# Second weights loaded in another row order, and the first expert step reordered on four engines

### What does this kernel compute?

```python
scores = xf @ Wr.T
top_vals, top_idx = jax.lax.top_k(scores, TOPK)
gates = jax.nn.softmax(top_vals, axis=-1)
G = jnp.zeros((N, K), xf.dtype).at[jnp.arange(N)[:, None], top_idx].set(gates)
h = jnp.einsum('nd,krd->nkr', xf, A)
out = jnp.einsum('nkr,kdr->nd', h * G[:, :, None], B)
...
x = x + _L0_xattn_ref(_layernorm(x, axis=-1), ctx_4096, ...)
x = x + _L0_ffn_ref(_layernorm(x, axis=-1), L0_ffn_A, L0_ffn_B, L0_ffn_Wr)
```

### Which lines change?

Row `j*128 + p` of the turned second weights is loaded into partition `p`, in place of row `8*p + j`; the parts are then written to `(j p)` without steps, where they were written to `(p j)` in steps of eight numbers. The first of the eight jobs is moved ahead on TensorE (behind `hidden(0)` of step 0), ScalarE and VectorE. The variance of batch 3 is moved from step 0 to step 1 on TensorE, VectorE and GpSimd: `average(3)` now stands behind `hidden(0)` of step 1. GpSimd's step 1 does `hidden_lo(0)` first, and has both `invert_blocks(3)` and `invert_blocks(4)`.

```diff
--- before.py
+++ after.py
@@ -334,7 +334,7 @@
             if n < A_JOBS:
                 k, c = (0, EXPERTS + (n - 1) * P) if n < 3 else ((n - 3) // 3 + 1, (n - 3) % 3 * P)
                 return ra[k][i][:, :, c:c + P]
-            return wb[i][n - A_JOBS][:, :].rearrange("q (p j) -> q j p", j=NCH)
+            return wb[i][n - A_JOBS][:, :].rearrange("q (j p) -> q j p", j=NCH)
 
         def raw_count(n):
 
@@ -349,7 +349,7 @@
                 src = A.rearrange("k r d -> (k r) d")[(n - 1) * P:n * P, :]
             else:
                 dst = dst.rearrange("p (j c) -> p j c", j=NCH)
-                src = b_dram.rearrange("(p j) c -> p j c", j=NCH)[:, :, (n - A_JOBS) * P:(n - A_JOBS + 1) * P]
+                src = b_dram.rearrange("(j p) c -> p j c", j=NCH)[:, :, (n - A_JOBS) * P:(n - A_JOBS + 1) * P]
             eng.dma_start(dst, src).then_inc(raw_loaded[RAW_SLOT[n]], 16)
 
         def sums_at(u):
@@ -544,11 +544,18 @@
                                    ALU.subtract).then_inc(h_lo_ready, 1)
 
             def mix_step(t, par, tri):
+                if isinstance(t, int) and t == 1:
+                    pool.wait_ge(o_stored[1], 16 * BATCHES // 2)
+                    hidden_lo(0)
+                    invert_rows(2)
+                    invert_blocks(3)
+                    scale_blocks(3)
+                    rows_lo(2)
+                    invert_blocks(4)
+                    return
                 if due(t, 1):
                     invert_rows(t + 1)
                 if due(t, -1):
-                    if isinstance(t, int) and t == 1:
-                        pool.wait_ge(o_stored[1], 16 * BATCHES // 2)
                     hidden_lo(t - 1)
                 if isinstance(t, int) and t == 0:
                     invert_blocks(2)
@@ -556,7 +563,7 @@
                     scale_blocks(t + 2)
                 if due(t, 1):
                     rows_lo(t + 1)
-                if due(t, 3):
+                if due(t, 3) and not (isinstance(t, int) and t == 0):
                     invert_blocks(t + 3)
 
             def step(s, par, edge):
@@ -728,12 +735,13 @@
                     hidden_hi(t - 1)
                 if isinstance(t, int) and t == 0:
                     square_rows(2)
+                    weight_hi(A_JOBS)
                 if due(t, 0):
                     gate_exps(t)
                 if due(t, 1):
                     norm_rows(t + 1, (tri + 1) % 3)
                 if isinstance(t, int) and t == 0:
-                    for n in range(A_JOBS, A_JOBS + 4):
+                    for n in range(A_JOBS + 1, A_JOBS + 4):
                         weight_hi(n)
                     rows_hi(1)
                     for n in range(A_JOBS + 4, WEIGHT_JOBS):
@@ -1054,6 +1062,8 @@
                     residual(b, p, (tri + 1) % 3)
                 if isinstance(t, int) and t == 0:
                     sum_squares(2)
+                if isinstance(t, int) and t == 1:
+                    variance(3)
                 if due(t, 0):
                     top_scores(t)
                 if due(t, 1):
@@ -1063,6 +1073,7 @@
                     gate_hidden(t, 0)
                 if isinstance(t, int) and t == 0:
                     variance(2)
+                    weight_lo(A_JOBS)
                 if due(t, 1):
                     turn_rows(b)
                 if due(t, 0):
@@ -1070,13 +1081,14 @@
                     gate_hidden(t, 2)
                     turn_hidden(t)
                 if isinstance(t, int) and t == 0:
-                    for n in range(A_JOBS, WEIGHT_JOBS):
+                    for n in range(A_JOBS + 1, WEIGHT_JOBS):
                         weight_lo(n)
                 if due(t, 2):
                     turn_back(v, par)
                 if due(t, 3):
                     block_rows(u, p)
                     sum_squares(u)
+                if due(t, 3) and not (isinstance(t, int) and t == 0):
                     variance(u)
 
             def last_step(par):
@@ -1352,12 +1364,16 @@
                     pe.wait_ge(x_lo_ready, t + 1)
                     wait_for(pe, h_gated, 3 * t)
                     hidden(0)
+                    if isinstance(t, int) and t == 0:
+                        turn_b(A_JOBS)
+                    if isinstance(t, int) and t == 1:
+                        average(3)
                     hidden(1)
                     if isinstance(t, int) and t == 0:
                         average(2)
                     hidden(2)
                 if isinstance(t, int) and t == 0:
-                    for n in range(A_JOBS, WEIGHT_JOBS):
+                    for n in range(A_JOBS + 1, WEIGHT_JOBS):
                         turn_b(n)
                 if due(t, -1):
                     pe.wait_ge(h_lo_ready, t)
```

### What does the profiler show before the change?

The page is one execution under the profiler, slowest core; times in us unless marked ns, Lnnn a source line. Parts: engine busy times, 40 slices in busy tenths (PEclk is TensorE's granted clock), DMA queues, the critical chain, the costliest instruction groups (busy, mean ns, idle before and its releaser), DMA issues.

```text
span 1885.9 us, 28175 instructions
## 1 busy us (share of the span) xinstructions
PE 1812.2 (96%) x9820; PEld 1559.3 (83%) x9820; DVE 1494.7 (79%) x1983; ACT 1044.4 (55%) x1267; POOL 1138.7 (60%) x552
## 2 busy tenths in 40 slices
PE   5999999999999999999999987999999999999998
PEld 4788788788878878888887776999999999999997
DVE  6988888888888888888888976777777777777751
ACT  3878787887878788787878753222222222222210
POOL 3757666675766667576666744555555555555541
PEclk9999999999999999999999988999999999999999
DMA  4112122221212222121222353444444444444431
GB/s 129 49 59 84 59 73 68 70 60 58 83 58 72 70 70 61 58 83 58 72 70 89 105 187 107 165 164 157 156 156 156 157 159 162 158 162 163 163 128 62
DMA packets 156651, 199.12 MB, mean 106 GB/s; under 512 B 75904, under 2 KB 118528, under 8 KB 156608
## 3 DMA queue, kind: packets, MB, share of 16 engines
q1 hardware_dynamic: 142960, 174.95, 28.5%
q0 software_dynamic: 4608, 16.78, 2.9%
q10 hardware_dynamic: 9040, 6.82, 1.2%
HBM read 131.40 MB, written 71.30 MB: 107 GB/s over the span
## 4 chain that ended last, share of the span: by engine, by line
PE 77%; DVE 9%; issue 8%; ACT 5%; DMA 0%; SPq 0%; ACTq 0%; POOL 0%; POOLq 0%; DVEq 0%
PE ps L52 23%; PE ps L54 22%; PE ps L53 22%; PE ps L1256 6%; PE ps L1246 3%; DVE k_min L898 2%; ACT ek L635 2%; DVE ql L869 2%; DVE m_lo L929 1%; DVE q_sum L889 1%; ACT m_hi L660 1%; ACT qh L624 1%; ACT xn L671 1%; DVE w_b_lo L940 1%; DMA g<-in_L_xattn_g 0%
## 5 line engine op out<-in xcount | busy, mean ns | idle before, releaser
L513 POOL TENSOR_TENSOR eq<-eq,q_inv 128x1024 f32<-128x1024 f32 x128 | 242.5, 1904 | 132.7 <-DVE q_inv L894 132.7
L517 POOL TENSOR_TENSOR kT_lo<-kT,kT_hi 128x1024 fp32r<-128x1024 f32 x128 | 304.5, 2401 | 1.5 <-ACT kT_hi L617 1.4
L538 POOL TENSOR_TENSOR xT_lo<-work,xT_hi 128x1024 fp32r<-128x1024 f32 x32 | 76.5, 2392 | 312.7 <-ACT xT_hi L709 312.7
L52 PE MATMUL ps<-w_ra_hi,xT_hi 128*128 128x384 f32 (+1 forms) x768 | 251.1, 327 | 0.0
L54 PE MATMUL ps<-w_ra_hi,xT_lo 128*128 128x384 f32 (+1 forms) x768 | 251.0, 327 | 0.0
L53 PE MATMUL ps<-w_ra_lo,xT_hi 128*128 128x384 f32 (+1 forms) x768 | 251.0, 327 | 0.0
L635 ACT ACTIVATE ek<-ps,k_min 128x1024 f32<-128x1024 f32 x128 | 142.3, 1112 | 118.7 <-DVE k_min L898 118.7
L52 PE MATMUL ps<-w_b_hi,hT_hi 128*128 128x512 f32 x512 | 203.4, 397 | 3.6 <-POOL hT_lo L543 3.6
L54 PE MATMUL ps<-w_b_hi,hT_lo 128*128 128x512 f32 x512 | 201.3, 393 | 0.0
L53 PE MATMUL ps<-w_b_lo,hT_hi 128*128 128x512 f32 x512 | 200.8, 392 | 0.0
L528 POOL TENSOR_TENSOR rstd_c<-var_c,minus_half 128x32 f32<-128x32 f32 x32 | 174.4, 5451 | 25.1 <-DVE var_c L964 25.1
(11 more groups left out here) (142 smaller groups left out, 4798.0 us busy)
## 6 DMA issues: line engine op xcount, KB each, us to landing
x_sb<-in_x SPq DMA_DIRECT2D x64, 512.0 KB, 4.4
ctx_hi<-in_ctx POOLq DMA_DIRECT2D x32, 512.0 KB, 3.7
ctx_sb<-in_ctx SPq DMA_DIRECT2D x32, 512.0 KB, 3.4
attention_out<-o_sb SPq DMA_DIRECT2D x32, 512.0 KB, 2.6
o_sb<-attention_out SPq DMA_DIRECT2D x32, 512.0 KB, 4.7
x_turn<-x_blk SPq DMA_DIRECT2D x32, 512.0 KB, 2.6
work<-x_turn SPq DMA_DIRECT2D x128, 128.0 KB, 2.8
h_turn<-h_blk SPq DMA_DIRECT2D x32, 512.0 KB, 3.4
```

The lines of the kernel that those rows point to most:

```text
L52: pe.matmul(out, stat_hi, mov_hi, start=first, stop=False)
L513: pool.tensor_tensor(v, v, per_row(q_inv[:, i, :], 2 * HEADS, DH), ALU.mult).then_inc(q_normed, 1)
L517: pool.tensor_tensor(kT_lo[:, i % 2, :, :], kT[:, i % 2, :, :], kT_hi[:, i % 2, :, :].bitcast(F32), ALU.subtract).then_inc(kT_lo_ready, 1)
```

### What were the times without the change?

| what | value |
|---|---|
| median of 3 runs | 1889.69 us (1888.95 to 1889.94) |
| profiled execution, its time and its span | 1887.64 us and 1885.9 us |
| busy over the span: PE, DVE, ACT, POOL | 96%, 79%, 55%, 60% |
| PE busy, 1110 to 1120 us | 10.00 of 10.00 us |
| PE busy, 1120 to 1150 us (six stretches of 5 us) | 1.73, 2.78, 3.10, 3.59, 0.00, 1.54 us |
| granted clock in the same six stretches | 0.74, 0.50, 0.74, 0.66, 0.79, 0.50 |
| PE busy, 1155 to 1180 us | 25.00 of 25.00 us |

### Did it help?

The kernel needs nearly the same time, 0.48% less.

The changed kernel takes 1879.24 us, the median of 6 runs (1877.02 to 1881.55), against 1889.32 us for the kernel before, the median of 6 runs too (1888.83 to 1889.94). The ratio is 0.9952, with a 95% interval of 0.9942 to 0.9963: about 10.1 us less. The profiled execution has a span of 1878.0 us. Two executions of the kernel before that ran beside the experiments took far longer (3079.72 and 4615.60 us), and the ratios leave them out.

A forecast was written before the change was run, and what follows sets the result against it. TensorE bounds the second loop; shorter job rounds (6.1 to 4.3 us) and a wait cut from 4.9 to about 2 us start results near 1150, not 1162.8 us. Gain about 12.7 us: 1877.0 us, range 1872.5 to 1882.0.

The forecast's parts named there:

- never idle behind it: Second loop: TensorE never idle once its first result has begun at 1162.8 us, so savings ahead reach the end whole.
- the two copies: High and low parts of second-weight jobs: 1.0 and 1.2 us without steps, in place of 2.0 each.
- the last turning's end: Second-weight jobs on TensorE: last turning ends near 1132 to 1133 us in place of 1139.6.
- the loads of the second weights: DMA engines: three buffers, 4.6 us each, beside turned rows and hidden values; may trim the gain.
- the turned rows of batch 1: ScalarE may stand 1 to 2 us at the turned rows, which may trim the gain.
- the new row order that slows them: Strongest way to a slower kernel: loads three times as long, 13.8 us, kernel 1891.6 us; chance of slower 0.02.
- what had been forecast for the whole change: TensorE, step 1: results begin near 1150 us in place of 1162.8, a gain of about 12.7 us.
- a round of 4.3 us: Pair of second-weight jobs: a round falls from about 6.1 to about 4.3 us, turning staying 2.0 us at half clock.
- a wait of about 2 us for that average: TensorE, step 1: hidden group 0 goes first, leaving about 2 us of the 4.9 us wait for batch 3's average.
- hidden groups 1 and 2: TensorE, step 1: these groups need some 8.5 us more before results begin near 1150 us.
- The low part of batch 0's hidden values: GpSimd, step 1: low part, now ahead of the 6.4 us inverse, should be ready near 1143 us.
- That of batch 2's rows: Batch 2's rows, ready near 1159 us, just meet step 2 near 1162 us, so little is given back.

### Why was the prediction right, and what it mis-sized?

**Where the gain is.** The forecast said that TensorE is short of work ahead of its first result product and never idle behind it, so that what is saved ahead of it reaches the end whole. That held. The stretch from the first hidden product of step 0 to the first result product of step 1 shrank from 56.62 to 47.17 us. Behind it TensorE was busy in 50 of 50 us from 1150 to 1200 us and in every 100 us up to 1800 us. Only near the end did it wait once, for 3.61 us, and as long in the kernel before.

**The main cause.** Two savings that add made the measured 10.1 us (0.48%). The larger is the writing of the second weights' parts without steps: with the row order alone changed, the stretch shrank by 5.4 us and the kernel to 0.9967 of its time (0.9957 to 0.9977). The other is the new order of work: alone it took 3.6 us off the stretch and brought the kernel to 0.9976 (0.9967 to 0.9985). Their sum, 9.0 us, is nearly the 9.45 us of the two together.

**The copies.** The second weights are built in eight jobs: TensorE turns a block, ScalarE writes its high part, VectorE its low part. For the two copies the forecast was 1.0 and 1.2 us in place of 2.0 and 2.0, from the copies of the first weights that are written in longer runs; measured were 1.01 and 1.23 us.

**The term that was mis-sized.** The forecast let the jobs run at the pace of the engines and put the last turning's end near 1132.5 us, 26.4 us after the first hidden product. It came 29.8 us after it (1136.38 + 1.93 - 1108.52). The term that was too small is the price of the transfers, of which the sum has nothing. The forecast named them as what may trim the gain: the loads of the second weights at 4.6 us each, the median of three loads into one buffer, and 1 to 2 us for which ScalarE may stand at the turned rows of batch 1. These rows are stored to DRAM and fetched again, and the last piece of the fetch is what the chain of waits runs over: it took 7.42 us, and ScalarE stood 4.28 us for it in the midst of its copies. Two of the loads took 8.5 us, and TensorE stood 1.70 us for one of them. In the crowded part of the phase two loads had taken 5.8 and 7.7 us already in the kernel before, and no one stood for them, because copies of 2.0 us held the turnings back longer. With faster copies the landing is waited for: with the row order alone changed, TensorE stood 2.67, 0.89 and 0.73 us for three loads. The new order of work adds to it. The first job's low part on VectorE now goes ahead of the turning of batch 1's rows, so that the fetch of these rows begins together with the first of two loads (1122.55 and 1122.57 us), where it began 0.95 us ahead of it (1118.35 and 1119.30 us). All of them then share full DMA engines (shares of 1.01 and 1.05 in two windows of 5 us).

**What shows it.** With the last five loads cut to a quarter of their bytes, which leaves part of the weights out, the fetch's last piece took 4.33 us, the last turning ended 25.2 us after the first hidden product, and the stretch took 43.82 us. So the loads cost the changed kernel 4.6 us up to the last turning and 3.35 us in the whole stretch. It isn't the new row order that slows them: with the row order alone changed, the two loads behind the hidden groups took 5.9 and 7.9 us, where they had taken 5.8 and 7.7 us, and with the old row order and the new order of work one took 9.0 us. Nor is it the store of batch 0's hidden values: held back behind the jobs, it left the fetch's last piece at 7.93 us and the stretch at 47.67 us. About half may be a matter of place: with the rows turned on VectorE ahead of the first low part, ScalarE's wait fell to 1.06 us and the stretch to 45.57 us, though the times of that kernel don't stand clear of the changed one's.

**Where luck helped.** The 43.82 us with quarter loads are almost what had been forecast for the whole change (1150 - 1106.1 = 43.9 us), but not step by step. There the last turning ended 1.2 us sooner than forecast; its last round took 3.45 us, with a turning of 1.1 us at full clock, where a round of 4.3 us with a turning of 2.0 us at half clock had been reckoned. Behind the average it took 11.4 us to the first result, where some 8.5 us had been reckoned.

**The average behind a hidden group.** Hidden group 0 of step 1 now runs ahead of the average of batch 3's variance. The forecast was a wait of about 2 us for that average and some 8.5 us for hidden groups 1 and 2 behind it. The wait was 3.47 us. The average came 4.9 us behind the last low part, just as in the kernel before, but group 0 ran at full clock from its third product on and was through in 4.1 us, where it had taken 5.5 us, largely at half clock, behind the average of the kernel before. From the average to the results it was 10.2 us. In the window from 1145 to 1150 us, behind that wait, the granted clock was 0.66 of 2.4 GHz, a mixture of its two levels of 1.2 and 2.4 GHz, and the first product of group 1 took 0.67 us, where such a product took 0.33 us at full clock. Against this, the last turning's end and the average stood 7.2 us apart where 8.5 us had been reckoned, so the two errors nearly cancel, and that is luck. With the variance put back into step 0 the stretch took 50.11 us: the move is worth 2.9 us between these two traces.

**What was not to be given back.** The low part of batch 0's hidden values was ready 39.1 us into the stretch, ahead of the results at 47.17 us. That of batch 2's rows was ready at 1165.74 us, 1.15 us before the hidden products of step 2 began (1166.89 us). Both came in time, the second one narrowly, as forecast.

### What carries over to other kernels?

When a copy is written in steps, compare its duration with that of the same copy written in runs: the difference can be taken by choosing in the load which row lands in which partition. Here that left the landing times as they were (5.9 and 7.9 us against 5.8 and 7.7). Then look at each load of the stretch one by one: a landing that no one waits for in the slow kernel is waited for in the fast one, and a median over the phase hides the slowest. A wait for a chain of small stages costs less behind a block of independent products than in front of it, even if not all of it is hidden.

### What did the runs show of the hardware?

- The same copy of 128 x 1,024 numbers from PSUM took 1.01 us on ScalarE and 1.23 us on VectorE when written without gaps, and 2.03 and 2.00 us when each number of four bytes was written 32 bytes from the last.
- A load of 512 KB in pieces of 512 bytes landed 4.0 to 4.8 us after its issue in the quieter part of the phase of the kernel before, and 8.5 us after it in the changed kernel with one or two other loads, the fetch of the turned rows and a store in flight. Cutting those loads to a quarter brought the fetch's last piece from 7.42 to 4.33 us; holding the store back left it at 7.93 us. The Trainium skill, "DMA: Bandwidth & Descriptors", section "Issuing engines are not separate DMA queues", says that transfers started by different engines run interleaved on the same 16 DMA engines; the traces agree, as loads issued by ScalarE delayed the fetch issued by SyncE.
- The first hidden product of step 0 began between 1105.44 and 1108.52 us in the eight traces, though the compute engines do the same work ahead of it in all; the two ends of the range are kernels whose loads ahead of it are alike too (the whole change, and the same with the store held back). So the spans of two single traces can differ by 3 us with no change behind it, a third of the effect sought; the stretch to the first result product, measured from its own start, is free of that.
- Eight turnings of 128 x 128 took 1.09 us at full and 1.93 us at half clock, and two kernels with the same instructions on TensorE got the one or the other: with the store held the last one took 1.92 us (granted clock 0.50), with the loads quartered 1.09 us (1.00).
